# A fused graph-attention and mixture-of-experts kernel: experts and places chosen for two groups of graphs at once, row addresses by matmul, long list loads and spins

**Trace summary.** One profiled execution on the slowest core, in us unless ns is written; L12 is line 12 of the kernel. 1 busy time (PEld: TensorE's weight loads), 2 busy tenths in 40 slices (PEclk: granted clock), 3 DMA queues, 4 the chain that ended last, 5 costly groups with the idle time before them and its releaser, 6 DMA issues.

```text
span 432.0 us, 13228 instructions
## 1 busy us (share of the span) xinstructions
PE 382.1 (88%) x3191; PEld 332.1 (77%) x3191; DVE 295.7 (68%) x1619; ACT 295.2 (68%) x874; POOL 255.1 (59%) x311
## 2 busy tenths in 40 slices
PE   7689988899888898888865968999999999999994
PEld 3358777777776777777665426999999999999994
DVE  4367899999999999999985554756644444443331
ACT  2379988898888898888751204777777777776662
POOL 4111335665755756654667456777777777777643
PEclk9559999999999999999988577999999999999998
DMA  7512012222122200000001016676766666666650
GB/s 238 179 54 94 14 55 78 79 73 68 39 77 83 78 23 30 22 22 30 22 29 42 29 40 189 180 190 183 195 179 187 186 177 183 187 177 184 179 150 24
DMA packets 37592, 45.86 MB, mean 106 GB/s; under 512 B 7056, under 2 KB 30352, under 8 KB 37520
## 3 DMA queue, kind: packets, MB, share of 16 engines
q1 hardware_dynamic: 30944, 31.25, 25.4%
q0 software_dynamic: 6144, 13.64, 10.5%
q10 hardware_dynamic: 432, 0.13, 0.1%
HBM read 36.08 MB, written 8.91 MB: 104 GB/s over the span
## 4 chain that ended last, share of the span: by engine, by line
PE 44%; DVE 36%; issue 10%; POOL 5%; DMA 2%; ACT 1%; SPq 1%; POOLq 0%; DVEq 0%
PE bank L765 14%; PE bank L776 13%; DVE z L869 8%; DVE bn L835 4%; POOL out L450 4%; PE bank L655 3%; PE bank L670 2%; DVE cols L884 2%; PE bank L756 2%; PE bank L637 2%; PE bank L777 2%; DVE outn L945 1%; DVE top L984 1%; PE bank L622 1%; PE bank L625 1%
## 5 line engine op out<-in xcount | busy, mean ns | idle before, releaser
L568 ACT ACTIVATE gT<-bank,WS 128x128 f32<-128x128 f32 x310 | 96.9, 364 | 49.7 <-PE bank L765 45.4
L1181 DVE SCALAR_TENSOR_TENSOR XR<-bank,XR 128x128 f32 x155 | 54.4, 351 | 81.8 <-PE bank L777 77.3
L765 PE MATMUL bank<-x_all,WS 128*128 x620 | 101.4, 287 | 1.1 <-ACT x_all L577 1.1
L776 PE MATMUL bank<-experts,gT 128*128 x620 | 95.1, 277 | 0.0
L765 PEld LDWEIGHTS bank<-x_all,WS 128*128 128x128 f32 x620 | 82.4, 194 | 3.2 <-ACT x_all L577 1.5
L776 PEld LDWEIGHTS bank<-experts,gT 128*128 128x128 f32 x620 | 82.4, 194 | 0.0
L495 ACT ACTIVATE p<-z,nmax 128x128 f32<-128x128 f32 x256 | 81.7, 405 | 0.6 <-PE bank L637 0.6
L450 POOL DMA_INDIRECT out<-XR x64 | 62.2, 972 | 26.5 <-DVE XR L1181 14.9
L392 POOL DMA_INDIRECT rows_by_pair<-R,slot_i x64 | 65.2, 1020 | 18.0 <-issue 14.0
L441 POOL DMA_INDIRECT XR<-rows_by_pair,row_at x64 | 61.1, 955 | 23.3 <-issue 17.1
L655 PE MATMUL bank<-h,pT 128*128 128x132 f32 (+2 forms) x512 | 69.7, 280 | 0.0
(11 more groups left out here) (138 smaller groups left out, 562.6 us busy)
## 6 DMA issues: line engine op xcount, KB each, us to landing
WS<-in_w SPq DMA_DIRECT2D x155, 129.0 KB
x_all<-in_x SPq DMA_DIRECT2D x16, 256.0 KB, 2.8
xT<-in_xT SPq DMA_DIRECT2D x16, 256.0 KB, 3.2
adj_all<-in_adj SPq DMA_DIRECT2D x16, 64.0 KB, 3.0
experts<-in_w SPq DMA_DIRECT2D x1, 1024.0 KB, 7.9
rows_by_pair<-R,slot_i POOLq DMA_INDIRECT x64, 2.3
XR<-rows_by_pair,row_at POOLq DMA_INDIRECT x64
out<-XR POOLq DMA_INDIRECT x64
```

What stands on the lines that cost most here:

```text
L568: last = act.activation(gT[u % RING][:, i, :], up_ps[u % UPS][:, i * P:(i + 1) * P], ACT.Gelu, bias=WS[u % STAGES][:, B1C + i:B1C + i + 1])
L765: last = mm(up_ps[u % UPS][:, i * P:(i + 1) * P], WS[u % STAGES][:, i * P:(i + 1) * P], tile, start=True, stop=True)
L776: mm(ps, gT[u % RING][:, i, :], parts[i], start=(i == 0), stop=False)
L1181: stt(total, down_ps[u % RING][:, 0:P], weight, total, ALU.mult, ALU.add).then_inc(combined, 1)
```

**Old kernel.**

| what | value |
|---|---|
| time, median of 3 runs | 431.74 us (430.73 to 434.04) |
| time of the profiled execution | 433.75 us |
| its span, first to last instruction | 432.0 us |
| PE busy | 382.1 us (88%), 3191 instructions |
| DVE busy | 295.7 us (68%), 1619 instructions |
| ACT busy | 295.2 us (68%), 874 instructions |
| POOL busy | 255.1 us (59%), 311 instructions |
| mean granted TensorE clock | 0.940 |

**Reference program.**

```python
def _L0_gnn_ref(x, adj_mask, W, att_src, att_dst):
    h = jnp.einsum('blc,oc->blo', x, W).reshape(Bb, Ll, HEADS, HD).transpose(0, 2, 1, 3)
    a_src = jnp.sum(h * att_src, axis=-1, keepdims=True)
    a_dst = jnp.sum(h * att_dst, axis=-1, keepdims=True)
    e = a_src + jnp.swapaxes(a_dst, 2, 3)
    e = jnp.where(e >= 0, e, NEG_SLOPE * e)
    e = jnp.where(adj_mask[:, None, :, :], e, fill)
    out = jnp.einsum('bhij,bhjd->bhid', jax.nn.softmax(e, axis=-1), h)
    return out.transpose(0, 2, 1, 3).reshape(Bb, Ll, COUT)

def _L0_ffn_ref(x, gate_w, gate_b, W1, b1, W2, b2):
    probs = jax.nn.softmax(xf @ gate_w + gate_b, axis=-1)
    top2_vals, top2_idx = jax.lax.top_k(probs, 2)
    cw = jnp.zeros((N, Ee)).at[jnp.arange(N)[:, None], top2_idx].add(top2_vals)
    def step(acc, params):
        w1, bb1, w2, bb2, we = params
        h = jax.nn.gelu(xf @ w1 + bb1, approximate=False)
        return (acc + we[:, None] * (h @ w2 + bb2), None)
    ...

x = x + _L0_gnn_ref(_layernorm(x), adj, ...)
x = x + _L0_ffn_ref(_layernorm(x), ...)
```

**Change tried.**

- The choice of experts and places is made for two groups (eight tiles) in one chain of instructions for groups 0 to 11, and for one group for groups 12 to 15. The places of a pair of groups are due four slots later than before, and the rows wait in a ring of 8 buffers in place of 4.
- The rows of the 64 tiles are addressed by two small matmuls over the ends of the 28 segments, all at once, in place of eight rounds of three VectorE instructions, seven of which stood among the visits.
- The list of visits is read into registers 32 visits (16 words) at a time in place of 8 (4 words), and is padded to a multiple of 32.
- TensorE gets more spins (matmuls whose result is not used): around the first row turning and in the first four slots, and in the passage to the second stage, 33 there in place of 20.
- The splitting of b2 and two constant casts move from slot 2 to slot 10.

```diff
-    XNS, ROWS_IN, CHUNK, OUTS = 4, 8, 8, 8
-    BLOCK = 8
+    XNS, ROWS_IN, OUTS = 4, 8, 8
+    BLOCK = 32
...
-    LOADS, RN, HN, ZN = 4, 4, 5, 3
+    LOADS, RN, HN, ZN = 4, 8, 5, 3
     LAST = 3
+    PAIRED = 12
...
+        sets = [(q, 2) for q in range(0, PAIRED, 2)] + [(q, 1) for q in range(PAIRED, GROUPS)]
+        set_of = [b for b, (_, n) in enumerate(sets) for _ in range(n)]
+        last_of = [q + n - 1 for q, n in sets]
+        def spread(b):
+            return sets[b][1] == 2 and last_of[b] + 1 < PAIRED
+        def joint(S, tight, wide):
+            for b, last in enumerate(last_of):
+                if S == H * last + (wide if spread(b) else tight):
+                    return b
+            return None
...
+                for b, (first, n) in enumerate(sets):
+                    for at in range(n * T):
+                        due = H * last_of[b] + (20 if spread(b) else 16) + (at if first < GROUPS - LAST else 0)
+                        if S == due:
+                            scatter(first + at // T, at % T)
...
                 if (q := group(S, -2)) is not None:
+                    if q == 0:
+                        spin(6, seven[:])
                     row_unit(q)
-                if (q := group(S, 13)) is not None:
-                    if q == GROUPS - 1:
+                    if q == 0:
+                        spin(6, seven[:])
+                if 0 <= S < 4:
+                    spin(3, seven[:])
+                if (b := joint(S, 13, 17)) is not None:
+                    if last_of[b] == GROUPS - 1:
                         spin(10)
-                    rank_unit(q)
+                    rank_unit(b)
...
-            spin(10)
+            spin(8)
+            pe.wait_ge(ends_made, 1)
+            mm(edge_ps[0:PAIRS, 0:1], seg[:, 1, :], ident[:, 0:1], start=True, stop=True)
+            mm(edge_ps[0:PAIRS, 1:2], seg[:, 3, :], ident[:, 0:1], start=True, stop=True).then_inc(ends_turned, 1)
+            spin(5)
+            pe.wait_ge(past_made, 2)
+            mm(edge_ps[:, 8:8 + G], each_one[:], past[:, 1, :], start=True, stop=False)
+            mm(edge_ps[:, 8:8 + G], after[:], past[:, 3, :], start=False, stop=True).then_inc(skip_done, 1)
...
+            spin(4)
             pe.wait_ge(listed_made, 1)
...
-            spin(10)
+            spin(16)
...
-                topc.mark(dve.reduce_max(first, key[:, 0], X))
+                topc.mark(dve.reduce_max(first, key0, X))
...
-                topc.mark(tt(code[:], first, second, ALU.add))
+                topc.mark(tt(code[:, 0:n], first, second, ALU.add))
...
-                places.mark(tt(rank[:, 0], each(run[q % 2][:], PAIRS), ahead, ALU.add))
+                places.mark(tt(rank[:, 0, 0:n], each(run[b % 2][:], n, PAIRS), ahead, ALU.add))
...
-                if (q := group(S, 15)) is not None:
-                    chains.append(placed[q])
-                if (q := group(S, 13)) is not None:
-                    chains.append(routed[q])
+                if (b := joint(S, 15, 19)) is not None:
+                    chains.append(placed[b])
+                if (b := joint(S, 13, 16)) is not None:
+                    chains.append(routed[b])
+                if (b := joint(S, -99, 15)) is not None and spread(b):
+                    chains.append(part(routed[b], 4))
                 if (q := group(S, 12)) is not None:
-                    for _ in logits(q):
-                        pass
-                    routed[q] = route(q)
-                    if q < GROUPS - LAST + 1:
-                        some(routed[q], 10)
+                    take_gate(q)
+                if (b := joint(S, 12, 12)) is not None:
+                    logits(b)
+                    routed[b] = route(b)
+                    if spread(b):
+                        some(routed[b], 4)
+                    elif last_of[b] < GROUPS - LAST + 1:
+                        some(routed[b], 10)
...
-                if S == 2:
+                if S == 10:
                     once()
...
+            def find_edges():
+                dve.wait_ge(ends_turned, 1)
+                where.link(dve.tensor_copy(edge[:], edge_ps[0:PAIRS, 0:2]))
+                beyond, full, reached, part, near = (past[:, i, :] for i in range(5))
+                end_of, gap_of = edge[:, 0:1], edge[:, 1:2]
+                where.link(ts(beyond, consts[0:PAIRS, C_FIRST:C_FIRST + G], -1.0, end_of, ALU.mult, ALU.add))
+                where.mark(stt(near, beyond, float(P), beyond, ALU.is_lt, ALU.mult))
+                where.mark(ts(full, beyond, 0.0, gap_of, ALU.is_le, ALU.mult))
+                where.link(ts(reached, beyond, float(P), gap_of, ALU.is_lt, ALU.mult))
+                where.link(dve.reduce_max(within[:], near, X))
                 where.end()
-                tt(row_at[:, i * CHUNK:(i + 1) * CHUNK], skipped[:], at, ALU.add).then_inc(where_made, 1)
-            find_rows(0)
+                tt(part, reached, full, ALU.subtract).then_inc(past_made, 1)
+                ts(after[:], consts[0:PAIRS, C_UNIT:C_UNIT + P], within[:], -999.0, ALU.subtract, ALU.is_ge).then_inc(past_made, 1)
+            def find_rows():
+                dve.wait_ge(skip_done, 1)
+                tt(row_at[:], edge_ps[:, 8:8 + G], consts[:, C_POS:C_POS + G], ALU.add).then_inc(where_made, 1)
...
-                if u in FIND:
-                    find_rows(FIND.index(u) + 1)
```

More of the change, by code:

```diff
@@ L69, in bass_gat_moe_kernel @@
     C_POW = C_PAIR + PAIRS
-    PLAN = C_POW + E
+    C_FIRST = C_POW + E
+    PLAN = C_FIRST + G
     OFFSET = 16 * (G - 1) + E
@@ L142, in bass_gat_moe_kernel @@
         outn = sb("outn", [P, T, P])
-        R = [sb(f"R{i}", [P, T, ROW]) for i in range(RN)]
+        R_all = sb("R_all", [P, RN, T, ROW])
+        R = [R_all[:, i] for i in range(RN)]
         bn2 = sb("bn2", [P, T, 6])
         xn2T = sb("xn2T", [P, T, P])
[L146 to L159, removed]
+        lg0 = sb("lg0", [P, 2 * T, E])
+        lg = sb("lg", [P, 2 * T, E])
+        lmax = sb("lmax", [P, 2 * T])
+        lsh = sb("lsh", [P, 2 * T, E])
+        ex = sb("ex", [P, 2 * T, E])
+        esum = sb("esum", [P, 2, 2 * T])
+        exr = sb("exr", [P, 2 * T, E])
+        best = sb("best", [P, 3, 2 * T])
+        key = sb("key", [P, 2, 2 * T, E])
+        tied = sb("tied", [P, 2 * T, E])
+        top = sb("top", [P, 3, 2 * T, E])
+        left = sb("left", [P, 2 * T, E])
+        code = sb("code", [P, 2 * T])
+        member = sb("member", [P, 2 * T, PAIRS], bf16)
         run = [sb(f"run{i}", [P, PAIRS]) for i in range(2)]
-        rank = sb("rank", [P, 2, T, PAIRS])
-        slot = sb("slot", [P, T])
-        slot_i = [sb(f"slot_i{i}", [P, T], u32) for i in range(2)]
+        rank = sb("rank", [P, 2, 2 * T, PAIRS])
+        slot = sb("slot", [P, 2 * T])
+        slot_i = [sb(f"slot_i{i}", [P, 2 * T], u32) for i in range(2)]
         base = sb("base", [P, PAIRS])
         seg = sb("seg", [P, 7, PAIRS])
-        passed = [sb(f"passed{i}", [P, CHUNK, PAIRS]) for i in range(2)]
-        skipped = sb("skipped", [P, CHUNK])
+        edge = sb("edge", [PAIRS, 2])
+        past = sb("past", [PAIRS, 5, G])
+        within = sb("within", [PAIRS, 1])
+        after = sb("after", [PAIRS, P])
+        each_one = sb("each_one", [PAIRS, P])
         row_at = sb("row_at", [P, G], u32)
@@ L188, in bass_gat_moe_kernel @@
         up_ps, down_ps, xT_ps = bank[0:3], bank[3:7], bank[7]
+        edge_ps = bank[2]
         XT = x_all
@@ L387, in scatter @@
             def scatter(q, t):
+                b = set_of[q]
+                at = (q - sets[b][0]) * T + t
+                if at == 0:
+                    pool.wait_ge(slot_made, b + 1)
                 if t == 0:
-                    pool.wait_ge(slot_made, q + 1)
                     pool.wait_ge(number_made, q + 1)
                 pool.indirect_dma_start(
-                    rows_dram, bass.IndirectOffsetOnAxis(ap=slot_i[q % 2][:, t:t + 1], axis=0),
+                    rows_dram, bass.IndirectOffsetOnAxis(ap=slot_i[b % 2][:, at:at + 1], axis=0),
                     R[q % RN][:, t, :].bitcast(i32), None).then_inc(scattered[q % RN], 16)
@@ L425, in at_slot @@
                     second_root(q)
[L426 to L431, removed]
+                for b, (first, n) in enumerate(sets):
[3 more added lines that the diff above has]
+                            scatter(first + at // T, at % T)
             slots(at_slot)
             def gather(t):
-                pool.wait_ge(where_made, t // CHUNK + 1)
+                pool.wait_ge(where_made, 1)
                 if t >= ROWS_IN:
@@ L454, in _ @@
             for i in range(RN):
-                pool.wait_ge(scattered[i], 16 * T * GROUPS // RN)
+                pool.wait_ge(scattered[i], 16 * T * len(range(i, GROUPS, RN)))
             EARLY = G // 2 + 4
@@ L534, in make_mask, with gate_exp @@
                 act.activation(mask[q % 2][:], xg(adj_all, q), ACT.Copy, scale=BIG, bias=-BIG).then_inc(mask_made, 1)
[L536 to L541, removed]
```

(146 more changed lines are left out.)

18 lines of the change are left out of this document (11 added, 7 removed).

**Outcome.** New time over old: 0.9863, so faster.

The changed kernel takes 427.4 us, the median of 4 runs (425.14 to 427.98), beside 432.89 us of the kernel before on the same chip (430.73 to 434.2): a ratio of 0.9863 with a 95% interval of 0.9823 to 0.9903. It is faster by 1.4%, or 5.5 us; 15 us had been forecast, and the time lies above the forecast range. The profiled execution took 427.98 us, its span 426.2 us at a mean granted clock of 0.958.

What follows compares the result with a forecast made beforehand. VectorE was taken to bound the attention stage, TensorE after pairing. Pairing's 12 us, about 1 us from spins at each end and perhaps 1 from fewer list loads gave 431.7 - 15 = 417 us, range 409 to 424.

Steps and rivals of the forecast that it cites:

- VectorE set the pace: Attention stage, 60 to 100 us: VectorE busy 38.24 of 40 us; with pairs 10.6 us a group, below TensorE's 11.6.
- the chain for two groups: VectorE's choice of experts: 24 instructions on eight tiles take 5.7 us for two groups in place of 9.6.
- The period from group to group: Attention stage: one group takes 12.1 us, an estimate, in place of 13.11, as engines wait slot by slot.
- 1.0 us for each of 12 groups, 12 us: Attention stage: the shorter period saves 1.0 us in each of 12 groups, 12 us of the total.
- The strongest counter-case: Attention stage: bursts in VectorE's queue starve TensorE and ScalarE, spins delay matmuls; about 433 us (within 1%: chance 0.06).
- Spins at the start: Start, at half clock from 16 to 24 us: more spins bring the clock up sooner, about 1 us.
- Spins in the passage: Passage, clock 0.90 on average from 250 to 300 us: more spins bring it up sooner, about 1 us.
- longer list loads: Loads of the list: fewer of them may give another microsecond.
- the row addresses: Addresses by matmul: they have time while the last rows are scattered; nothing counted for them.

**Why the prediction was wrong.**

**The main cause.** The prediction was right on the stage that it looked at and wrong in adding that stage's gain to the end. When VectorE read out the attention sums of group 13, the changed kernel was 12.8 us ahead of the kernel before; at the read-out of group 15 it was 6.3 us ahead, and 5.8 at the end. The 6.5 us were lost because choosing for two groups at once delays the scatters of groups 8 to 11 by four to eight slots, into the slots in which the last groups need GpSimd. VectorE waited 11.7 us for the two buffers of places, which the delayed scatters had yet to read; scatters of 1.26 us each stood ahead of the norm and the residual sum of the last groups in GpSimd's queue; and TensorE, left without work, fell to half clock (0.50 from 212 to 226 us). Without pairs these waits are gone, and the two read-outs lie 22.9 us apart in place of 27.8. In all three traces with these waits they lie 27.2 to 27.8 us apart, in the five without them 21.4 to 25.2.

With the delayed scatters issued earlier, two a slot, and spins to keep the clock up, the kernel took 421.7 us, a ratio of 0.9733. In its trace the stretch gives back 4.9 of the 6.5 us, and 2.7 us more come from the passage behind it, which now runs at a higher clock. Neither measure alone is clear of the noise: earlier scatters 425.5 us, spins 426.9 us. Four buffers for places in place of two, 427.8 us, took the 11.7 us of waits away and left 10.1 us of waits for GpSimd; the read-outs came within 22.5 us of each other in the one trace, the fastest of ten runs, but the median gained nothing.

**Right: VectorE set the pace, and pairing takes it away.** The prediction put the chain for two groups at 5.7 us in place of 9.6. The means of its 24 instructions in the profile after add up to 5.67 us: 1.52 for the four of 224 elements, 3.45 for the sixteen of 64, 0.70 for the four short ones. The period from group to group was forecast at 12.1 us and measured, from the read-out of group 0 to that of group 11, at (172.70 - 38.36) / 11 = 12.2 us, with TensorE now the busiest engine (36.53 of 40 us from 60 to 100 us). Up to group 13 this won 12.8 - 3.8 = 9.0 us, where 12 had been put down.

**The step that failed: "1.0 us for each of 12 groups, 12 us".** It multiplies a shorter period by the number of groups and sends the product to the end. The last groups are not periodic: what was put off must still be done there. The delayed scatters stand at nothing in the sum: neither GpSimd's queue nor the wait for the buffers that they hold occurs in it, and they took back 6.5 of the 9.0 us that pairing had won. GpSimd had 32 scatters to issue from slot 56 on, where the kernel before had 24; the eight more are 8 x 1.26 = 10 us of its queue. Without pairs the same kernel takes 433.1 us, a ratio of 1.0009, so by the medians the pairs carry the whole measured gain; with pairs group 13 was read out 9.8 us earlier than without, and group 15 only 4.9.

**The strongest counter-case had the right kind of harm in the wrong place.** It held that bursts of the pairs' instructions in VectorE's queue would starve TensorE and ScalarE throughout the stage. They did not: the period shortened as forecast. The harm came from the scatters that the pairs put off, and at the end of the stage only.

**Spins at the start, forecast as about 1 us: too small.** The 24 spins kept the clock at 1.00 from 8 to 32 us, where it had been 0.57 on average, and group 0 was read out 3.8 us earlier. Without them the kernel takes 430.9 us, 3.5 us more.

**Spins in the passage and longer list loads, forecast as 1 us each: no gain seen.** From the read-out of group 15 to the first matmul of the second expert layer the kernel before takes 32.1 us and the changed one 32.5. The 16 spins behind the list held TensorE from 250.83 to about 255.6 us, while the first gathered tile was normed by 254.2 us: they brought the clock up and delayed the first transposition by over 1 us. From that first matmul to the end it is 166.8 us before and 166.9 after. Neither part was taken out by itself; the traces leave no gain of theirs to explain.

**Right: the row addresses cost nothing.** They were ready at 248.6 us, and the first gather, which waits for the last scatter to land, began at 251.25 us.

**What stays open.** Without pairs the spins at the start should have left some 3 us at the end, and none were measured; in the one trace of it, half of them are lost to a half clock behind group 14, and runs of one kernel lie up to 7 us apart. How much of this stretch's clock is chance was not settled. Nor was it settled how the lost 6.5 us divide between the waits for places, GpSimd's queue and the clock: four buffers together with the spins were not tried.

**What to carry to other kernels.**

When work is batched to relieve a bottleneck, follow what the batch releases later: list every queue that takes it on, and count its instructions in the last few periods, where nothing comes behind to hide them. A gain per period is a gain at the end only if the drain is no longer than before; compare one landmark per group in both traces, and look for the cause where the lead shrinks. Where two costs lie side by side, undoing either alone may show little in the time; undo both before ruling either out.

**What the runs showed of the hardware.**

VectorE's short instructions were stretched while GpSimd added two tiles. The timelines of VectorE and of GpSimd in the changed kernel:

```profile
229.60 2.08 DVE L1055 TENSOR_TENSOR member<-consts,code 128x112 bf16<-128x112 f32 x1
```

```profile
230.27 1.27 POOL L407 TENSOR_TENSOR R_all<-outn,x_all 128x512 f32<-128x512 f32 x1
```

This instruction takes 0.27 us elsewhere; here it took 2.08 us and ended 0.14 us after GpSimd's sum. In the same kernel line 1065 took 1.08 us (0.17 in the median), beside the sum at 214.59 us. The Trainium skill, SBUF — State Buffer, section "Who interferes with whom", says that VectorE with two inputs in SBUF contends with a GpSimd instruction that reads SBUF, and that the later one is blocked until the other is done. These two pairs of records agree for instructions that end with GpSimd's; that VectorE's began first by the record is not explained by it.

TensorE's clock fell while it waited: in the changed kernel it stood idle for 6.1 us up to 213.6 us, the granted clock was 1.00 from 206 to 208 us, 0.78 from 208 to 210 and 0.50, its lower level of 1.2 GHz, from 210 to 226. From 230 to 236 us it was 0.50 again, and six spins of 512 columns took 2.56 us on the chain there, 0.427 us each. The Trainium skill, TensorE: Matmul & The Clock Gate, section "Wait — 56ns, not 53.3ns?", gives 426.7 ns from start to start for 512 columns at the lower clock; the trace agrees.
